# Output stage of a fused two-layer kernel: another frame of slots for its matmuls and their consumers

## What was changed

The output stage has 32 slots instead of 33. For most operations the slot changes, with four other edits: WkT, WvT, WrT are issued in this order, at slots 0, 1, 3, and their waits on ScalarE's results go, except WrT's on kv; the mean of squares goes to bank 6 and the first read of it releases the pick matmuls; the rstd broadcast goes to a free quarter of bank 5; the two matmuls of Wd, once both at slot 31, are at 29 and 30. The fuse matmuls of the layer before move from bank 6 to bank 7. Arithmetic and sizes stay. The slots:

| operation | engine | before | after |
|---|---|---|---|
| WrT, WkT, WvT | PE | 0, 1, 2 | 3, 0, 1 |
| r (tanh), k (copy) | ACT | 0, 1 | 4, 2 |
| rb copy; attn; x3 and vp | ACT; DVE; POOL | 14; 14; 15 | 15; 15; 16 |
| logits matmul; tanh; route steps | PE; ACT; DVE | 17; 17; 17-22 | 18; 19; 19-24 |
| convolution | POOL | 17 | 18 |
| tanh of the gates | ACT | 22 | 23 |
| m1, m2, m3 | DVE | 24, 27, 30 | 25, 26, 28 |
| gT copy; pick matmuls | ACT; PE | 25; 26 | 26; 27 |
| pass and relu products; their adds | DVE; POOL | 31; 31 | 29; 30 |
| Wd matmuls; res | PE; DVE | 31, 31; 32 | 29, 30; 31 |

The core of the diff, TensorE's part:

```diff
-        TAIL, AFTER = 33, 33
+        TAIL, AFTER = 32, 32
...
-            if k in (0, 1, 2):
-
+            if k in (0, 1, 3):
+
+                q = (0, 1, None, 2)[k]
                 if k == 0:
                     eng.wait_ge(l_h, (p + 1) * PT)
                     pos(eng, t_at, p)
-                elif k == 1:
-                    eng.wait_ge(t_r, p + 1)
-                else:
-                    eng.wait_ge(t_k, p + 1)
-                eng.matmul(AB5[:, k * PW:(k + 1) * PW], w(("WrT", "WkT", "WvT")[k]), Hs[:, S], start=True, stop=True,
-                           skip_group_check=True).then_inc(t_kv, 1)
+                elif k == 3:
+                    eng.wait_ge(t_v, p + 1)
+                eng.matmul(AB5[:, (1, 2, 0)[q] * PW:((1, 2, 0)[q] + 1) * PW], w(("WkT", "WvT", "WrT")[q]), Hs[:, S],
+                           start=True, stop=True, skip_group_check=True).then_inc(t_kv, 1)
             elif k == 9:
 
                 eng.wait_ge(t_sq, p + 1)
-                pos(eng, t_gT, p)
-                eng.matmul(AB4[:, 128:129], sq2[i][:, :], meanw[:, 0:1], start=True, stop=True,
+                pos(eng, t_pass, p - 1)
+                eng.matmul(AB6[:, 0:1], sq2[i][:, :], meanw[:, 0:1], start=True, stop=True,
                            skip_group_check=True).then_inc(t_ms, 1)
...
-            elif k == 26:
+            elif k == 27:
 
                 eng.wait_ge(t_gT, p + 1)
-                pos(eng, t_pass, p)
+                if p + 1 < PIECES:
+                    eng.wait_ge(t_n, NEWTON * (p + 1) + 1)
...
-            elif k == 31:
+            elif k in (29, 30):
+                q = k - 29
                 eng.wait_ge(t_m3, p + 1)
-                for q in range(2):
-                    mm = eng.matmul(AB7[:, 0:PW], w("Wd")[:, q * 128:(q + 1) * 128], m3_[i][:, q * PW:(q + 1) * PW],
-                                    start=(q == 0), stop=(q == 1), skip_group_check=True)
-                mm.then_inc(t_acc, 1)
+                mm = eng.matmul(AB7[:, 0:PW], w("Wd")[:, q * 128:(q + 1) * 128], m3_[i][:, q * PW:(q + 1) * PW],
+                                start=(q == 0), stop=(q == 1), skip_group_check=True)
+                if q:
+                    mm.then_inc(t_acc, 1)
```

More of the change, by code:

```diff
@@ L1415, in last_pe @@
                 eng.wait_ge(k_n, cb + 1)
-                mm = eng.matmul(PS[:, 6, at], WfG[:, i, :],
+                mm = eng.matmul(PS[:, 7, at], WfG[:, i, :],
                                 ln_b[:, 2 * j:2 * j + 2, TH:] if i else ln_f[:, at], start=(t == 20), stop=(i == 1),
@@ L1449, in last_dve @@
                 eng.scalar_tensor_tensor(half(x1[:, :], cb, "t b")[:, 2 * j:2 * j + 2, :],
-                                         PS[:, 6, j * 128:(j + 1) * 128].rearrange("p (b t) -> p b t", t=TH),
+                                         PS[:, 7, j * 128:(j + 1) * 128].rearrange("p (b t) -> p b t", t=TH),
                                          bF[:, 0:1], half(xT, cb)[:, 2 * j:2 * j + 2, :], ALU.add, ALU.add)\
@@ L1474, in tail_pe @@
                     pos(eng, t_at, p)
-                elif k == 1:
-                    eng.wait_ge(t_r, p + 1)
-                else:
-                    eng.wait_ge(t_k, p + 1)
-                eng.matmul(AB5[:, k * PW:(k + 1) * PW], w(("WrT", "WkT", "WvT")[k]), Hs[:, S], start=True, stop=True,
-                           skip_group_check=True).then_inc(t_kv, 1)
+                elif k == 3:
+                    eng.wait_ge(t_v, p + 1)
+                eng.matmul(AB5[:, (1, 2, 0)[q] * PW:((1, 2, 0)[q] + 1) * PW], w(("WkT", "WvT", "WrT")[q]), Hs[:, S],
+                           start=True, stop=True, skip_group_check=True).then_inc(t_kv, 1)
             elif k == 9:
                 eng.wait_ge(t_sq, p + 1)
-                pos(eng, t_gT, p)
-                eng.matmul(AB4[:, 128:129], sq2[i][:, :], meanw[:, 0:1], start=True, stop=True,
+                pos(eng, t_pass, p - 1)
+                eng.matmul(AB6[:, 0:1], sq2[i][:, :], meanw[:, 0:1], start=True, stop=True,
                            skip_group_check=True).then_inc(t_ms, 1)
             elif k == 13:
-                eng.wait_ge(t_v, p + 1)
+                eng.wait_ge(t_r, p + 1)
                 eng.matmul(AB5[:, 0:PW], w("WoT"), yy[i][:, :], start=True, stop=True, skip_group_check=True)
@@ L1492, in tail_pe @@
                 eng.wait_ge(t_n, NEWTON * (p + 1))
-                eng.matmul(AB5[:, PW:2 * PW], rs[i][:, :].to_broadcast([128, 128]), ident, start=True, stop=True,
+                eng.matmul(AB5[:, 3 * PW:4 * PW], rs[i][:, :].to_broadcast([128, 128]), ident, start=True, stop=True,
                            skip_group_check=True).then_inc(t_o, 1)
-            elif k == 17:
+            elif k == 18:
                 eng.wait_ge(t_vv, p + 1)
@@ L1501, in tail_pe @@
                 pos(eng, t_res, p)
+                if p == 0 and q == 0:
+                    eng.wait_ge(k_x1, 5)
                 wt = w("Wg" if q < 2 else "Wu")[:, q % 2 * 128:(q % 2 + 1) * 128]
@@ L1517, in tail_pe @@
                 mm.then_inc(t_pick, 1)
-            elif k == 31:
+            elif k in (29, 30):
+                q = k - 29
                 eng.wait_ge(t_m3, p + 1)
-                for q in range(2):
-                    mm = eng.matmul(AB7[:, 0:PW], w("Wd")[:, q * 128:(q + 1) * 128], m3_[i][:, q * PW:(q + 1) * PW],
-                                    start=(q == 0), stop=(q == 1), skip_group_check=True)
-                mm.then_inc(t_acc, 1)
+                mm = eng.matmul(AB7[:, 0:PW], w("Wd")[:, q * 128:(q + 1) * 128], m3_[i][:, q * PW:(q + 1) * PW],
+                                start=(q == 0), stop=(q == 1), skip_group_check=True)
+                if q:
+                    mm.then_inc(t_acc, 1)
         def tail_act(eng, p, k):
             i = p % 2
-            if k == 0:
-                eng.wait_ge(t_kv, 3 * p + 1)
+            if k == 4:
+                eng.wait_ge(t_kv, 3 * p + 3)
                 eng.activation(rr[i][:, :], AB5[:, 0:PW], ACT.Tanh, scale=0.5 / LIFT).then_inc(t_r, 1)
-            elif k == 1:
+            elif k == 2:
                 eng.wait_ge(t_kv, 3 * p + 2)
@@ L1540, in tail_act @@
                    .then_inc(t_y0, 1)
-            elif k == 14:
+            elif k == 15:
                 eng.wait_ge(t_o, p + 1)
-                eng.activation(rb[i][:, :], AB5[:, PW:2 * PW], ACT.Copy).then_inc(t_rb, 1)
-            elif k == 17:
+                eng.activation(rb[i][:, :], AB5[:, 3 * PW:4 * PW], ACT.Copy).then_inc(t_rb, 1)
+            elif k == 19:
                 eng.wait_ge(t_lg, p + 1)
                 eng.activation(tl[i][:, :], AB4[:, 136:136 + E], ACT.Tanh, scale=0.5).then_inc(t_tl, 1)
-            elif k == 22:
+            elif k == 23:
                 eng.wait_ge(t_gu, p + 1)
                 eng.activation(tg[i][:, :], AB7[:, 0:2 * PW], ACT.Tanh, scale=0.5).then_inc(t_tg, 1)
-            elif k == 25:
+            elif k == 26:
                 eng.wait_ge(t_tr, p + 1)
@@ L1571, in tail_dve_slot @@
             if k == 2:
-                eng.wait_ge(t_kv, 3 * p + 3)
+                eng.wait_ge(t_kv, 3 * p + 2)
                 eng.wait_ge(t_k, p + 1)
@@ L1591, in tail_dve_slot @@
                 eng.wait_ge(t_ms, p + 1)
-                newton(1, eng.tensor_scalar(var[i][:, :], AB4[:, 128:129], 4e-6, None, ALU.add))
+                newton(1, eng.tensor_scalar(var[i][:, :], AB6[:, 0:1], 4e-6, None, ALU.add))
                 newton(2, eng.tensor_copy(lf[i][:, :], var[i][:, :].bitcast(U32)))
@@ L1609, in tail_dve_slot @@
                 route(2, eng.tensor_tensor(sel2[i][:, :], s2[i][:, :], bias2[:, :], ALU.add))
-            elif k == 18:
+            elif k == 20:
                 route(3, eng.max(top8[i][:, :], sel2[i][:, :]))
                 route(4, eng.max_index(idx8[i][:, :], top8[i][:, :], sel2[i][:, :]))
-            elif k == 19:
+            elif k == 21:
                 route(5, eng.tensor_copy(idf2[i][:, :], idx8[i][:, 0:2]))
@@ L1617, in tail_dve_slot @@
                                                           ALU.is_equal, ALU.mult))
-            elif k == 20:
+            elif k == 22:
                 route(8, eng.tensor_tensor(hs[i][:, :], ha[i][:, :], hb[i][:, :], ALU.add))
@@ L1621, in tail_dve_slot @@
                 eng.tensor_scalar(den2[i][:, :], den2[i][:, :], 2e-9, None, ALU.add).then_inc(t_dn, 1)
-            elif k == 21:
+            elif k == 23:
                 eng.wait_ge(t_dn, 3 * p + 1)
@@ L1629, in tail_dve_slot @@
                 route(10, eng.tensor_copy(parts2[i][:, 0:E], cb2_[i][:, :]))
-            elif k == 22:
+            elif k == 24:
                 route(11, eng.tensor_tensor(rest2[i][:, :], cb2_[i][:, :], parts2[i][:, 0:E], ALU.subtract))
@@ L1634, in tail_dve_slot @@
                                             ALU.subtract))
-            elif k == 24:
+            elif k == 25:
                 eng.wait_ge(t_tg, p + 1)
@@ L1638, in tail_dve_slot @@
                    .then_inc(t_m1, 1)
```

(14 more changed lines are left out.)

## The program it belongs to

```python
# second layer, behind the LSTM (h: 8 x 128 x 128)
r = sigmoid(h @ Wr.T); k = h @ Wk.T; v = h @ Wv.T
cum = cumsum(k * v / scale, axis=1)          # over time, scale = decay ** t
y = rmsnorm(r * (cum * scale))
x3 = x2 + y @ Wo.T
vp = x3 * gate                               # the gate is computed earlier
# routed block: sigmoid scores of vp @ fWr, top 2 of 8 experts, normalised
# experts 0-3: (silu(vp @ Wg) * (vp @ Wu)) @ Wd; 4 and 6: vp; 7: relu(vp); 5: none
out = x3 + causal_conv4(vp) + sum(weight_e * expert_e)
```

## Baseline

| | |
|---|---|
| time, median of 3 | 783.05 us (782.55 to 783.14) |
| the profiled execution | 785.76 us, span 783.7 us |
| granted clock, mean | 0.763 |
| last stage, first and last LSTM step begin on VectorE | 485.8 and 756.3 us |
| busy, whole span | PE 637.6, DVE 588.9, ACT 455.5, POOL 437.0 us |

### Its profile

The page is one execution under the profiler, slowest core; times in us unless marked ns, Lnnn a source line. Parts: engine busy times, 40 slices in busy tenths (PEclk is TensorE's granted clock), DMA queues, the critical chain, the costliest instruction groups (busy, mean ns, idle before and its releaser), DMA issues. The chain is left out here.

```text
span 783.7 us, 15252 instructions
## 1 busy us (share of the span) xinstructions
PE 637.6 (81%) x5408; PEld 498.4 (64%) x5408; DVE 588.9 (75%) x1534; ACT 455.5 (58%) x1120; POOL 437.0 (56%) x369
## 2 busy tenths in 40 slices
PE   6998388877887977877777887989989999898664
PEld 4333155565554755546666776979888888797553
DVE  3422599989999899987998987445767667676756
ACT  2524678988799987996887771353333333333211
POOL 0660499998899989999898963000303213030322
PEclk9999689979999999999899987555555555555555
DMA  9001143323233223331222310000000000000000
GB/s 372 37 0 47 50 118 108 108 68 94 95 107 98 72 82 108 112 96 55 82 95 81 108 68 1 2 3 2 2 3 5 5 3 5 2 6 1 5 5 8
DMA packets 21995, 45.39 MB, mean 58 GB/s; under 512 B 2464, under 2 KB 3616, under 8 KB 21536
## 3 DMA queue, kind: packets, MB, share of 16 engines
q1 hardware_dynamic: 21920, 44.42, 17.4%
HBM read 43.36 MB, written 1.05 MB: 57 GB/s over the span
## 5 line engine op out<-in xcount | busy, mean ns | idle before, releaser
L1144 PE MATMUL PS<-cf,hC 128*128 128x128 f32 x1024 | 150.4, 294 | 20.7 <-POOL hC L1297 13.0
L1144 PEld LDWEIGHTS PS<-cf,hC 128*128 128x128 f32 x1024 | 127.1, 153 | 52.0 <-POOL hC L1297 23.7
L1297 POOL TENSOR_TENSOR hC<-p,Crow 128x1024 f32<-128x1024 f32 x46 | 108.7, 2363 | 23.8 <-DVE p L1338 23.8
L1338 DVE TENSOR_TENSOR_SCAN p<-PS,mid 128x1024 f32<-128x1024 f32 x45 | 102.8, 2286 | 17.1 <-ACT PS L1221 12.4
L1083 PEld LDWEIGHTS PS<-hp,Wh 128*128 128x128 bf16 x2540 | 85.9, 106 | 43.1 <-DVE hp L1790 39.0
L1083 PE MATMUL PS<-hp,Wh 128*128 128x8 f16 x2540 | 93.2, 170 | 24.2 <-DVE hp L1790 21.7
L1267 POOL TENSOR_TENSOR mid<-dtu,Brow 128x1024 f32<-128x1024 f32 x45 | 106.2, 2362 | 11.4 <-DVE dtu L560 11.0
L1754 ACT ACTIVATE gt<-PS 128x32 f32<-128x32 f32 x128 | 25.2, 197 | 131.8 <-PE PS L1083 122.8
L1221 ACT ACTIVATE PS<-dt,Aneg 128x512 f32<-128x512 f32 x134 | 86.7, 680 | 20.2 <-DVE p L1338 12.1
L1338 DVE TENSOR_TENSOR_SCAN p<-mid,PS 128x1024 f32<-128x1024 f32 x41 | 93.1, 2272 | 0.8 <-ACT mid L1221 0.4
L1236 ACT ACTIVATE p<-dtuT,p 128x256 f32<-128x256 f32 x184 | 79.4, 497 | 0.0
(11 more groups left out here) (326 smaller groups left out, 1323.7 us busy)
## 6 DMA issues: line engine op xcount, KB each, us to landing
Crow<-rows_bc SPq DMA_DIRECT2D x68, 256.0 KB, 3.2
Brow<-rows_bc SPq DMA_DIRECT2D x67, 256.0 KB, 3.4
p<-pack SPq DMA_DIRECT2D x1, 4133.0 KB, 16.0
cb<-conb SPq DMA_DIRECT2D x1, 1184.0 KB, 18.4
p<-pack SPq DMA_DIRECT2D x1, 1024.0 KB, 6.8
p<-pack SPq DMA_DIRECT2D x1, 528.5 KB, 3.8
rows_bc<-dtr SPq DMA_DIRECT2D x4, 128.0 KB, 3.2
y<-res SPq DMA_DIRECT2D x8, 64.0 KB, 1.6
```

Source lines behind the costliest of these rows:

```text
L1144: mm = eng.matmul(PS[:, YB[q], at:at + 128], hC[g % RING][:, h, (2 * q + b) * 128:(2 * q + b + 1) * 128], ident, start=(n == 0 and at == 0 ...
L1297: eng.tensor_tensor(hC[g % RING], hst[g % RING], Crow[:, j % CROWS, :].unsqueeze(1).to_broadcast([128, 2, HALF]), ALU.mult)\
L1338: eng.tensor_tensor_scan(flat(hst[g % RING]), a, b, 0.0, ALU.mult, ALU.add).then_inc(s_h, 1)
```

## On the chip

The kernel needs nearly the same time, 0.36% less.

Timed beside each other, the changed kernel took 781.51 us (median of 12 runs, 779.6 to 783.56) and the kernel before 783.61 us (12 runs, 781.93 to 786.73). The ratio is 0.9964, interval 0.9949 to 0.9979: faster, by about 2.8 us by the ratio and 2.1 us by the two medians.

A forecast was written before the change was run, and what follows sets the result against it. Time was taken as 128 LSTM slots plus the drain, TensorE setting a slot where its work exceeds the recurrence's gap. 783.05 + 7.5 - 3 - 2.5 = 785.1 us, range 780.0 to 789.0.

The forecast's parts named there:

- the doubled TensorE slots: Slots 3, 13 and 14 get a second output matmul, 0.53 us each; less slot 15's fall, +7.5 us over five frames.
- The wait in slot 9: Mean matmul no longer waits there for ScalarE's gT: 0.49 us less in six frames, -3 us.
- The drain: Behind the last slot, kv of the last piece starts near 759.3 instead of 762.37 us; counted as -2.5 us.
- VectorE's regrouped work and GpSimd's moved adds: VectorE's load regrouped, some slots over a microsecond; GpSimd's adds leave slots 15 and 0; taken as cancelling.
- That the doubled TensorE slots set the time in slots 13 and 14: TensorE has more than its gap to fill in slots 13 and 14, so each grows from 1.99 to 2.52 us.
- My rival outcome: Doubled matmuls vanish in slots GpSimd and VectorE already stretch; about 2 of 7.5 us paid, 779.6 us; chance of faster 0.26.

## Afterwards

### Why the prediction was wrong

785.1 us was forecast, slower, and the kernel became faster: ratio 0.9964, 781.51 us against 783.61. In what follows a slot is one LSTM step with what stands beside it, a frame is 16 slots, the loop is the LSTM steps from 16 on, and the drain is what lies behind the last one. The main cause of the measured outcome is one wait that went: TensorE's mean-of-squares matmul no longer waits, in slot 9 of each frame, for ScalarE's copy of gT made in the same slot. With that wait alone taken out of the kernel before, the output stage is 3.25 us shorter and the ratio is 0.9948, as much as the whole change (3.22 us, 0.9964). Everything else in the change sums to about nothing: +1.8 us in the loop, -1.8 us in the drain.

Two steps of the prediction failed: it took the doubled TensorE slots for 7.5 us and they cost 4.85, and it put what VectorE's and GpSimd's moved work does at nothing, while the slots other than these and slot 9 became 3.64 us shorter. Either one put right turns the forecast to the faster side: 785.05 - 2.65 = 782.4 us, and 785.05 - 3.64 = 781.4 us, against 783.05 before.

- **The wait in slot 9: right, in place and nearly in size.** I read 2.41 against 1.92 us and took 3 us for six frames. With the wait alone removed the slot fell to 1.93, in the last frame from 2.25 to 1.90, and the loop by 2.9 us. With the whole change slot 9 gives 2.29 us (it takes 1.97, in one frame 2.18).
- **The drain: right in sum, for the reason in part.** I took 2.5 us, as the matmuls of k, v and r no longer wait for one another; 2.14 came. But with the new order of these three alone the drain fell by 0.8 us only. The logits matmul, which waits for GpSimd, stood between them until it too moved behind v.
- **TensorE's doubled slots: mis-sized.** I took 0.53 us for the second output matmul in each of slots 3, 13 and 14, less a little in slot 15, 7.5 us for five frames. Measured, these four slots grew by 4.85 us over the five frames; in the frame from step 80 by 0.25 + 0.43 + 0.42 - 0.09 = 1.01 us. The second output matmul adds 0.43, not 0.53; and slot 3 already took 2.18 us before, not 1.99, which the trace of before showed and I did not look up.
- **VectorE's regrouped work and GpSimd's moved adds "as cancelling": put at nothing, and the largest part of the miss.** Slots 0 to 2 fell from 7.16 to 6.40 us in the frame from step 80, by 4.03 us over the loop; all other slots together grew by 0.39. What shortened slots 0 to 2 is shown in part. VectorE's operations of the LSTM step are stretched where they meet a GpSimd operation between two tensors: over the last six frames all seven of them together took 11.2 us above 0.18 us each before and 6.3 after, and 9.7 of the 11.2 and 6.0 of the 6.3 fell on operations that ended within 0.06 us behind such a GpSimd operation. In the kernel before, slots 0 to 2 took 6.26 us in the one frame that no earlier piece's adds run into. But with the products and adds alone put back into the changed kernel slots 0 to 2 rose by 0.31 of the 0.76 us, the stretched time to 9.6 us and the stage by 1.5 us. The rest of the 0.76 is not taken apart.
- **That the doubled TensorE slots set the time in slots 13 and 14: right in the changed kernel's chain in four of the five frames, but not the only limit there.** With Wd's two matmuls, which the change splits over two slots, together again in slot 15, slots 13 to 15 took 6.76 us, as with the change: nothing was won, since VectorE, with the products and Newton steps stretched by GpSimd's adds, needs as long. In the frame behind the RNN, where TensorE has time to spare, VectorE alone holds slot 14 at 2.65 us, against 1.96 before. With only products and adds back slots 13 to 15 took 6.76 as well, by TensorE. With both they took 6.12. Two limits of the same height stand side by side there, so the split of Wd cost nothing as long as VectorE's load stood in the same slots.

The account of the two profiles is then: slot 9 -2.29 us, the doubled slots with slot 15 +4.85, slots 0 to 2 -4.03, all other slots +0.39, the drain -2.14, together -3.22 us. My rival outcome, 779.6 us, said that TensorE's doubled matmuls vanish in slots that are stretched already, so that only about 2 of the 7.5 us are paid. It named the right side for a reason that holds in part: 4.85 us were paid, not 2, and more came from slots 0 to 2, which it did not name. That its time lies near the measured one is luck.

### What to carry to other kernels

In a program whose slots each have a critical chain over several engines, first look for a wait that crosses engines inside one slot: here it was paid in full, and taking out that one was worth as much as a rearranged frame. Then cost each slot as the highest of the engines' own sums, not as a total. An edit that takes one of two equal limits away shows nothing, so both have to be taken out before either is called harmless. And don't book moved work of an engine off the critical path as zero if it can slow one that is on it.

### What the hardware showed

A GpSimd operation between two tensors in SBUF held VectorE operations back until it ended. In slot 0 of the kernel before (VectorE, then GpSimd):

```profile
724.83 0.43 DVE L1781 SCALAR_TENSOR_TENSOR PS<-vv 128x8 f32<-128x8 f32 x1
725.17 0.15 DVE L1783 SCALAR_TENSOR_TENSOR gt<-vv 128x8 f32<-128x8 f32 x1
725.25 0.42 DVE L1786 TENSOR_SCALAR oo<-gt 128x8 f32<-128x8 f32 x1
725.71 0.17 DVE L1790 TENSOR_TENSOR hp<-oo,tc 128x8 f16<-128x8 f32 x1
725.79 0.43 DVE L1791 TENSOR_TENSOR Hs<-oo,tc 128x8 f32<-128x8 f32 x1
```

```profile
724.77 0.46 POOL L1685 TENSOR_TENSOR tail_conv<-tail_conv,tail_relu 128x128 f32<-128x128 f32 x1
725.18 0.46 POOL L1672 TENSOR_TENSOR x<-x,tail_attn 128x128 f32<-128x128 f32 x1
725.72 0.47 POOL L1676 TENSOR_TENSOR vp<-x,g 128x128 f32<-128x128 f32 x1
```

The three stretched operations (L1781, L1786, L1791) take 0.16 or 0.17 us otherwise. They end at 725.26, 725.67 and 726.22, GpSimd's at 725.23, 725.64 and 726.19: each 0.03 us behind. Over the last six frames of the kernel before, the time above 0.18 us adds up to 3.9 us in slot 0, 1.1 in slot 1 and 3.1 in slot 2, though GpSimd works in all three. The Trainium skill, SBUF — State Buffer, section "Who interferes with whom", says that a VectorE instruction with two SBUF inputs, or in a two-port mode, and a GpSimd instruction that reads SBUF block each other whole: whichever comes first holds the shared ports to its end. These rows agree, with 0.25 to 0.27 us lost each time: GpSimd's operation starts 0.06 or 0.07 us ahead in each pair. L1781 and L1791 have two SBUF inputs; L1786 has one, and no run here shows its mode. As to which came first, another row does not fit: in the changed kernel a Newton step (two SBUF inputs) started 0.03 us ahead of GpSimd's add by the profile, and it was still the one stretched, from 0.21 to 0.50 us, in five frames.

What GpSimd does in that time matters. In the profiles of both kernels, from step 32 on, all 72 two-input VectorE operations of the LSTM step that started during a GpSimd tensor-tensor operation, at least 0.02 us behind its start and 0.2 us ahead of its end, ended behind it. All 48 that started so during one of the convolution's GpSimd products of a tensor and a scalar (tensor_scalar, 0.44 or 0.60 us, one tensor input from SBUF) ended ahead of its end, most of them at their usual 0.16 or 0.17 us and none above 0.29. These two rows of the changed kernel show one:

```profile
654.33 0.45 POOL L1712 TENSOR_SCALAR tail_conv<-vp,p 128x128 f32<-128x128 f32 x1 [0.18 <-POOL vp L1680]
654.37 0.16 DVE L1795 TENSOR_TENSOR Hs<-oo,tc 128x8 f32<-128x8 f32 x1
```

These GpSimd operations read SBUF too, and by the section they would have held the VectorE ones to their end; the measurement differs, and it decides here.

With the same operations in other places the stretched time of the LSTM's operations was 6.3 us in the changed kernel and 9.6 with the products and adds back.

The second of two output matmuls in a row cost 0.43 us on the chain where the first cost 0.53, or 0.63 in the one such slot without a preload (granted clock 0.5, TensorE at 1.2 GHz, in the profiles of these kernels from 655 us on).
